# One stage for the memory layer and the expert router, and the expert output biases added one stage later

## The diff under test

`memory_stage` and `route_stage` become one stage, `recall_route_stage`. In turn `c` every engine does chunk `c` of the memory work, the normalisation of chunk `c-1` and the choice and slots of chunk `c-2`. The first and second normalisation constants are computed for each chunk instead of once. The units of `slots` are now seven, the last one a single chunk. The turned rows, the router logits and the ranks no longer alternate between two banks of PSUM each. The bias part moves to the beginning of the grouped stage, in one-chunk steps, with two transposes of 128 columns for a chunk (both halves of the partitions used) instead of four, and with dummy matmuls (`spin`) between; the 64 dummy matmuls with which the grouped stage began are left out. `b2` is loaded twice, to the lower and the upper 64 partitions, and the expert weights are loaded at the merged stage's begin. `xn` lies in the first 64 columns of `qk_rows`.

```diff
-def memory_stage(nc, S, A):
+def recall_route_stage(nc, S, A):
+    UNITS = [(0, 1), (1, 1), (2, 2), (4, 1), (5, 1), (6, 1), (7, 1)]
+    unit_at = {first + chunks - 1: (u, first, chunks) for u, (first, chunks) in enumerate(UNITS)}
...
-def route_stage(nc, S, A):
-    UNITS = [(0, 1), (1, 1), (2, 1), (3, 1), (4, 2), (6, 2)]
...
+            def invert(c):                                   # DVE
+                tiles = slice(c * CH, c * CH + CH)
+                scale_st.start(dve, c)
+                dve.wait_ge(h_rooted, c + 1)
+                scale_st.do(V.reciprocal(S.rstd[:, tiles], S.rstd[:, tiles]))
+                V.scalar_tensor_tensor(nmr[:, tiles], S.stat[:, tiles, 0], -1.0, S.rstd[:, tiles], ALU.mult, ALU.mult
+                                       ).then_inc(scaled, 1)
+                scale_st.end()
...
+            for c in range(NCH + 2):                         # DVE
+                if c < NCH:
+                    mask(c)
+                if 1 <= c <= NCH:
+                    invert(c - 1)
+                if c >= 2:
+                    choose(c - 2)
+                if c < NCH:
+                    measure(c)
+                if c - 2 in unit_at:
+                    slots(*unit_at[c - 2])
+                if c < NCH:
+                    add_out(c)
+                    measure_sum(c)
             sl.mark("routed")
...
+            def turn_x(c):                                   # PE
+                pe.wait_ge(normed, c + 1)
+                if c + 1 < NCH:
+                    pe.wait_ge(combT_copied, c + 2)
+                if c > 0:
+                    pe.wait_ge(xT_copied, c)
...
+            def rank_rows(u, first, chunks):                 # was count(); banks 0 and 1 for all units
                 st.after(pe, "marked", first + chunks - 1)
+                pe.wait_ge(evacuated, 2 * min(first + chunks + 3, NCH))
+                if u > 0:
+                    sl.after(pe, ("ranks taken", u - 1))
...
+            turn_rows(0)                                     # PE
+            score(0)
+            turn_rows(1)
+            for c in range(NCH + 2):
+                if c < NCH:
+                    retrieve(c)
+                if c + 1 < NCH:
+                    score(c + 1)
+                if c < NCH:
+                    project(c)
+                if 1 <= c <= NCH:
+                    turn_x(c - 1)
+                if c - 2 in unit_at:
+                    rank_rows(*unit_at[c - 2])
+                if 1 <= c <= NCH:
+                    router(c - 1)
+                if c + 2 < NCH:
+                    if c - 2 in unit_at:
+                        sl.after(pe, ("ranks taken", unit_at[c - 2][0]))
+                    turn_rows(c + 2)
...
+            for c in range(NCH + 1):                         # ACT
+                if c < NCH:
+                    copy_comb(c)
+                if c >= 1:
+                    normal(c - 1)
+                    copy_x(c - 1)
+                if c < NCH:
+                    root(c)
+                if c + 2 < NCH:
+                    copy_rows(c + 2)
+                if c < NCH:
+                    root_h(c)
...
 def grouped_stage(nc, S, A):
...
+            combine(0)                                       # DVE; comb = hot0 * gate0 + hot1 * gate1
+            for c in range(NCH):
+                if c + 1 < NCH:
+                    combine(c + 1)
+                add_biases(c)                                # h += the two banks of chunk c
+            dve.wait_ge(biased, NCH)
             add_experts(0)
...
-            spin(64)                                         # PE
+            pe.wait_ge(S.b2_in, 32)
+            turn_combs(0)
+            for c in range(NCH):
+                if c + 1 < NCH:
+                    turn_combs(c + 1)
+                biases(c)
+                spin(4, 0)
             turn_x(0)
```

More of the change, by code:

```diff
@@ L948, in memory_stage @@
         stats_f = sb("h_stats", [128, CH, 6])
-        turned = sem("rows_turned")
+        nmr = sb("minus_mean", [128, B])
+        xT = sb("xT0", [D + 1, 2, W])
+        top = sb("top", [128, CH, 8])
+        top_i = sb("top_i", [128, CH, 8], U32)
+        top_f = sb("top_f", [128, CH, 2])
+        both = sb("both", [128, B, E0], BF16)
+        one = sb("one", [128, 1])
+        count = sb("count", [128, E0])
+        held = sb("held", [128, 2, E0])
+        turns = sb("page_turns", [128, E0])
+        added = sb("pages_added", [128, E0])
+        ends = sb("ends", [128, NU, E0])
+        page = sb("page", [128, E0])
+        step = sb("page_step", [128, E0])
+        move = sb("page_move", [128, E0])
+        over = sb("over", [128, E0])
+        base = sb("base", [128, E0])
+        rank = sb("rank", [128, 2 * CH, E0])
+        jump = sb("jump", [128, 2 * CH, E0])
+        slot_m = sb("slot_m", [128, 2 * CH, E0])
+        picked = sb("picked", [128, 2, 2 * CH, E0])
+        slot_f = sb("slot_f", [128, 2, B])
+        past = sb("past", [128, NU, E0])
+        passed = sb("passed", [128, NU])
+        first_slot = sb("first_slot", [128, 1])
+        owner = sb("owner", [128, 1])
+        rows_turned = sem("rows_turned")
         evacuated = sem("turned_copied")
-        scored = sem("scored")
+        matched = sem("scored")
         masks_done = sem("scores_masked")
@@ L959, in memory_stage, with _ @@
         fin_st = Steps(S, sem("h_stat_steps"), 2 * CH)
-        block = ctx.enter_context(nc.Block())
+        h_rooted = sem("h_rooted")
+        scaled = sem("h_scaled")
+        scale_st = Steps(S, sem("h_scale_steps"), 1)
+        normed = sem("x_normed")
+        turned = sem("x_turned0")
+        xT_copied = sem("xT_copied0")
+        routed = sem("router_scored")
+        st = Steps(S, sem("route_steps"), 4 + 4 + 1 + 1 + 2 + 1)
+        ranked = sem("ranked")
+        sl = Steps(S, sem("slot_steps"))
+        exped = sem("gate_exped")
+        owner_turned = sem("owner_turned")
+        scattered = [sem(f"scattered{k}") for k in range(2)]
+        block = ctx.enter_context(nc.Block())
+        @block.sync
+        def _(sp):
+            for half in (0, D):
+                sp.dma_start(S.w1_0[half:half + D, :, :], A["w1_0"].rearrange("e d h -> d e h")).then_inc(S.experts_in, 16)
+                sp.dma_start(S.b2_0[half:half + D, :], A["b2_0"]).then_inc(S.b2_in, 16)
+            sp.dma_start(S.b1_0[:, :], A["b1_0"]).then_inc(S.experts_in, 16)
+            sp.dma_start(S.w2_0[:, :, :], A["w2_0"].rearrange("e h d -> h e d")).then_inc(S.experts_in, 16)
         @block.vector
@@ L967, in mask @@
             def mask(c):
-                dve.wait_ge(scored, c + 1)
+                dve.wait_ge(matched, c + 1)
                 if c > 0:
@@ L1003, in measure_sum @@
-                st.start(dve, c)
+                fin_st.start(dve, c)
                 norm_st.after(dve, "added", c)
                 for k in range(CH):
-                    st.done(V.bn_stats(stats_f[:, k, :], S.h[:, c * CH + k, :]))
+                    fin_st.done(V.bn_stats(stats_f[:, k, :], S.h[:, c * CH + k, :]))
+                fin_st.wait()
+                for k in range(CH):
+                    fin_st.done(V.bn_aggr(S.stat[:, c * CH + k, :], stats_f[:, k, :]))
+                fin_st.mark("measured")
@@ new lines, in measure_sum, with choose @@
+                fin_st.end()
+            def invert(c):
[6 more added lines that the diff above has]
+                scale_st.end()
+            def choose(c):
+                st.start(dve, c)
+                tiles = slice(c * CH, c * CH + CH)
+                dve.wait_ge(routed, c + 1)
+                for k in range(CH):
+                    st.done(V.max(top[:, k, :], S.ps[5][:, E0 * k:E0 * k + E0]))
@@ L1023, in _ @@
-            measure_sum(NCH - 2)
-            add_out(NCH - 1)
-            measure_sum(NCH - 1)
+                    st.done(V.max_index(top_i[:, k, :], top[:, k, :], S.ps[5][:, E0 * k:E0 * k + E0]))
+                st.mark("chosen")
+                st.done(V.tensor_tensor(S.gates[:, 1, tiles], top[:, :, 1], top[:, :, 0], ALU.subtract))
+                st.wait()
+                st.do(V.tensor_copy(top_f[:, :, :], top_i[:, :, 0:2]))
+                for j in range(2):
+                    st.done(V.tensor_tensor(S.hot[:, j, tiles, :], bc(S.iota_free[:, 0:E0].unsqueeze(1), [128, CH, E0]),
+                                            bc(top_f[:, :, j:j + 1], [128, CH, E0]), ALU.is_equal))
@@ new lines, in choose, with slots @@
+                st.wait()
+                st.done(V.tensor_tensor(both[:, tiles, :], S.hot[:, 0, tiles, :], S.hot[:, 1, tiles, :], ALU.add))
+                st.mark("marked")
+                st.end()
+            def slots(u, first, chunks):
+                n = CH * chunks
+                q = slice(CH * first, CH * first + n)
+                now, then = held[:, u % 2, :], held[:, (u + 1) % 2, :]
+                wide = lambda a: bc(a.unsqueeze(1), [128, n, E0])
```

(156 more changed lines are left out.)

357 lines of the change are left out of this document (57 added, 300 removed).

## What the kernel has to compute

```python
# end of the memory layer: a layer norm of what was retrieved, projected, added to the residual
lnx = (combined - mu) / jnp.sqrt(var + 1e-05) * ln_g + ln_b
h = h + (x + (lnx @ out_w + out_b))            # x = layernorm(h)

# first mixture of experts on xf = layernorm(h)
logits = xf @ Wr + br                           # 64 experts
topk_logits, topk_idx = jax.lax.top_k(logits, 2)
gates = jax.nn.softmax(topk_logits, axis=1)
combine = zeros((T, 64)).at[arange(T)[:, None], topk_idx].add(gates)
for e in range(64):
    y = relu(xf @ W1[e] + b1[e]) @ W2[e] + b2[e]
    out = out + combine[:, e:e + 1] * y         # so the biases b2 give combine @ b2
h = h + out
# then the grouped attention on layernorm(h)
```

## Where the time went without the edit

| what | value |
|---|---|
| median of 3 runs | 756.47 us |
| the profiled execution: its own time, its span | 755.7 us, 754.0 us |
| busy: PE, DVE, ACT, POOL | 492.3, 505.5, 234.6, 249.3 us |
| memory stage, 222 to 260 us: PE busy, DVE busy, granted TensorE clock | 32.79, 28.10 us, 0.90 |
| route stage, 260 to 325 us: the same | 26.92, 49.34 us, 0.53 |
| route stage, 325 to 350 us: the same | 4.09, 21.04 us, 0.57 |
| route stage's end, 350 to 370 us: the same | 15.81, 7.20 us, 0.50 |
| experts stage, 400 to 480 us: the same | 71.40, 47.55 us, 0.96 |
| POOL indirect DMAs that scatter (L1322), 64 of them | 63.9 us busy, 999 ns each, 0.30 us between two |
| POOL indirect DMAs that gather (L1778), 64 of them | 62.0 us busy, 969 ns each, 0.30 us between two |

### One profiled run, no edit

One profiled execution on the slowest core, in us unless ns is written; L12 is line 12 of the kernel. 1 busy time (PEld: TensorE's weight loads), 2 busy tenths in 40 slices (PEclk: granted clock), 3 DMA queues, 4 the chain that ended last, 5 costly groups with the idle time before them and its releaser, 6 DMA issues. The chain is left out here.

```text
span 754.0 us, 11878 instructions
## 1 busy us (share of the span) xinstructions
PE 492.3 (65%) x4133; PEld 351.6 (47%) x4134; DVE 505.5 (67%) x1676; ACT 234.6 (31%) x426; POOL 249.3 (33%) x327
## 2 busy tenths in 40 slices
PE   0598599500029653423779998565677768999997
PEld 0366467400027543312668783232344343777676
DVE  4688443499967858787367881376888853576666
ACT  0122132591005252100113330133444544444441
POOL 2122032175900007757445654566562000000000
PEclk9999999855559855565559998967978987999998
DMA  4035000000000096000025551011010000000000
GB/s 174 17 65 223 1 2 1 0 0 0 0 1 1 1 191 172 26 20 24 17 57 133 128 114 36 14 22 22 18 21 9 2 2 0 8 8 8 15 8 15
DMA packets 62169, 29.75 MB, mean 39 GB/s; under 512 B 48187, under 2 KB 59227, under 8 KB 61342
## 3 DMA queue, kind: packets, MB, share of 16 engines
q1 hardware_dynamic: 41118, 20.60, 10.7%
q10 hardware_dynamic: 16896, 4.20, 2.5%
q0 software_dynamic: 4096, 4.20, 2.2%
HBM read 17.44 MB, written 11.54 MB: 38 GB/s over the span
## 5 line engine op out<-in xcount | busy, mean ns | idle before, releaser
L1322 POOL DMA_INDIRECT slot_x<-xn,slot_u x64 | 63.9, 999 | 97.2 <-DVE slot_u L1263 78.3
L1778 POOL DMA_INDIRECT yg<-slot_y,slot_u x64 | 62.0, 969 | 28.7 <-issue 18.2
L2172 PE MATMUL banks<-w,hid 128*128 128x64 f32 x512 | 65.1, 281 | 0.0
L2172 PEld LDWEIGHTS banks<-w,hid 128*128 128x128 f32 x512 | 60.7, 195 | 7.2 <-issue 7.2
L2060 DVE TENSOR_TENSOR parts<-banks,share 128x512 f32<-128x512 f32 x32 | 34.4, 1074 | 36.3 <-PE banks L2172 36.3
L1035 PE MATMUL banks<-ident,qk_rows 128*128 128x128 f32 x32 | 6.1, 322 | 74.7 <-PEq L764 74.7
L1602 POOL COPY w1e<-w 64x128 f32 x128 | 39.4, 308 | 41.0 <-PE banks L1494 24.3
L2232 ACT ACTIVATE hid<-banks,b 128x512 f32<-128x512 f32 x64 | 40.3, 684 | 34.8 <-PE banks L2163 34.8
L1507 PE MATMUL banks<-w2e,hidT 128*128 128x64 f32 x256 | 35.7, 290 | 6.2 <-DVE hidT L1578 6.2
L1035 PEld LDWEIGHTS banks<-ident,qk_rows 128*128 128x128 f32 x32 | 3.9, 159 | 75.7 <-issue 75.0
L1821 PE MATMUL banks<-x3T,qkT 64*128 64x512 f32 (+1 forms) x96 | 30.4, 717 | 12.8 <-DVE h L1739 9.6
(11 more groups left out here) (384 smaller groups left out, 1257.7 us busy)
## 6 DMA issues: line engine op xcount, KB each, us to landing
slot_x<-zeros SPq DMA_DIRECT2D x4, 1024.0 KB, 7.0
w<-in_w SPq DMA_DIRECT2D x2, 2048.0 KB
xs<-slot_x SPq DMA_DIRECT2D x32, 128.0 KB, 2.4
slot_y<-ys ACTq DMA_DIRECT2D x32, 128.0 KB, 1.9
x_bc<-in_x SPq DMA_DIRECT2D x1, 2048.0 KB
idx_bc<-idx_scratch SPq DMA_DIRECT2D x1, 1024.0 KB, 4.7
slot_x<-xn,slot_u POOLq DMA_INDIRECT x64, 2.1
yg<-slot_y,slot_u POOLq DMA_INDIRECT x64, 2.5
```

The source lines that it names most:

```text
L1322: nc.gpsimd.indirect_dma_start(A["slot_x"], bass.IndirectOffsetOnAxis(ap=S.slot_u[:, j, b:b + 1], axis=0), S.xn[:, b, :], None).then_inc(s ...
L1778: nc.gpsimd.indirect_dma_start(yg[:, j, b, :], None, A["slot_y"], bass.IndirectOffsetOnAxis(ap=S.slot_u[:, j, b:b + 1], axis=0)).then_inc( ...
L2172: last = M(y_bank(k)[:, D * e:D * e + D], hid[:, r, e, T * k:T * k + T], S.w2_1[:, e, :], start=False, stop=(e == E1 - 1))
```

## On the chip

New time over old: 1.0054, so slower.

The changed kernel is a little slower: 760.06 us as the median of 20 runs (754.88 to 764.17) against 755.13 us (752.91 to 758.19, 20 runs). The ratio is 1.0054, with a 95% interval from 1.0033 to 1.0076. The profiled execution took 754.9 us (span 753.2 us), the fastest of the 20, so its trace shows where the time moves but not all of the loss.

A forecast was written before the change was run, and what follows sets the result against it. VectorE was taken to bound the two merged stages until the last slots, then GpSimd's scatters. 756.5 - 9 + 6.5 gave 754 us, and a slight lean to better hidden chains 752 us; range 741 to 764 in 8 cases of 10.

The forecast's parts named there:

- the sum of 754: Whole kernel: 756.5 us less 9 for the merge plus 6.5 for the moved biases gives 754 us.
- VectorE would wait in the merged turns, and the last slots come 14 us later: Merged stage: VectorE waits some 2 us a turn, so first mask to last slots takes 134 us instead of 120.
- The 8.5 us of refill: Route stage's begin: the merge removes 8.5 us between the last measured tile and the first MAX8.
- the low clock of the route stage: Merged turns: TensorE gets the route stage's 0.53, not the memory stage's 0.90; VectorE then waits some 2 us a turn.
- Behind the last slots only the last scatters remain: Merged stage's end: 8 scatters at 1.3 us, 2 us to land and the stage change remain behind the last slots.
- The sum of the merge, 9 us gained: Way to the experts: they begin at about 370 to 372 us instead of 379.3, 8 to 9 us gained.
- if the chains hide better: Merged turns: if the chains hide better behind `choose`, the gain is 5 us larger; a slight lean gives 752 us.
- The bias part takes 18 to 20 us, of which 11.9 hide behind the first gather: Grouped stage's begin: eight chunks at about 1.8 us of VectorE work; 6 to 7 us exceed the 11.9 us idle.
- The delay passes on in full, since the second gather waits for the first variance: Grouped stage: GpSimd's second gather waits for VectorE's first variance, so the excess of 6 to 7 us passes on in full.
- The experts stage stays as it is: Experts stage: the sum has no term for its length; only its begin moves, to about 370 to 372 us.
- The slow case, 765 us: TensorE stays at low clock: each turn waits 3 us, biases take 24 us; 0.14 chance of over 1% slower.

## Looking back

### Why the prediction was wrong

The forecast was 752 us, a gain of 4 us on 756.5, and the kernel lost 4 to 5 us (755.1 to 760.1 us, ratio 1.0054). The main cause of the outcome: the merge shortens the way to the experts by 17 us, but the bias part, which had cost the kernel 2.8 us at the route stage's end, costs 10.6 us in front of the first add of the grouped stage, and GpSimd's second gather waits behind that add's variance. With that one wait removed (the second gather issued ahead of it) the changed kernel took 747.5 us, ratio 0.9895; the same edit in the kernel before gained only 0.2%. With the bias part left out it took 744.9 us, ratio 0.9862. With the bias part moved and nothing merged the kernel took 766 to 776 us in four runs, ratio 1.0219 (1.0146 to 1.0292), and 1.014 by the two of them whose clock was the usual one. The merge with the bias part left where it was has not been run. A further 4.3 us went in the experts stage, which ran at the low clock for 27.9 us instead of 16.0.

The steps that failed against the kernel are two: the part of the bias work that stays exposed, put at 6 to 7 us and measured at 10.6, and the experts stage, put at no change and measured at 4.3 us longer. The merge's own step failed too, the other way: put at 8 to 9 us gained, measured at 17. In the profiled run these errors cancel, so that it took 754.9 us, close to the sum of 754, and that is luck. The median lies 5 us above it, which no term of the sum held and no trace of the changed kernel shows. Each step by itself:

- **VectorE would wait in the merged turns, and the last slots come 14 us later.** Wrong. The slots were put at 134 us; from first mask to last slots it took 120.8 us, before 119.8. VectorE's busy time before was given as 98 of 120 us; the trace has 93.7 (98 is the sum of the table's rows from 222 to 350 us), so there was more idle time to fill. The 8.5 us of refill stand in the trace (263.7 to 272.25 us), and 5.54 of them are the wait that the row of the first MAX8 shows. The work grew as forecast in kind (97.4 us after) and the idle time fell from 26.1 to 23.4 us. The chain mask, retrieve, score, project runs mostly beside `choose`: where `measure` waited, in the turns read, it was 1 to 4 us, and in others nothing. I had charged the low clock of the route stage to every turn; the stretch was granted 0.70.
- **Behind the last slots only the last scatters remain.** Right in kind, and here most of the gain lies: the last scatter is issued 9.5 us after the last slots instead of 24. I allowed 2 us and the stage change from there to the experts; in the trace 6.9 us lie between the end of the last scatter's instruction and the first load, and 7.0 with the bias part moved alone. The scatters land after a median of 2.2 us; what takes the other 5 is not shown.
- **The sum of the merge, 9 us gained.** Too small: 17.0 us in the tail. What failed in it is the 134 us for the merged turns: by the forecast's own terms they hold 103 us of VectorE work and 31 of waiting, measured are 97.4 and 23.4. The step from 754 to 752 us, "if the chains hide better", was right in its reason: they hid.
- **The bias part takes 18 to 20 us, of which 11.9 hide behind the first gather.** Right in kind, too low: 22.6 us to the first add, 10.6 exposed instead of 6 to 7. I took 1.8 us of VectorE work for a chunk; it is 1.55 us, but a turn takes 2.68 us, because VectorE also waits in each. The trace shows the chain: the products for chunk c+1 end, TensorE turns them, and only behind them in its queue multiplies chunk c, for which VectorE waits 1.13 us. That another order would overlap them was not tried.
- **The delay passes on in full, since the second gather waits for the first variance.** Right: 15.7 us lie between the first two adds, before and after, and 5.3 us with the gathers reordered.
- **The experts stage stays as it is.** This was assumed without saying it, and it is wrong: 82.9 instead of 78.6 us. TensorE works at 0.50, its level of 1.2 GHz, from the stage's begin until the granted clock rises. That took 16 us in the three traces without the merge (the stage lasted 78.6 to 79.1 us), 28 us in four with it (82.9 or 83.0 us) and 34 us in the other two (85.2 and 85.4 us): the stage's length follows the time at the low clock. Dummy matmuls ahead of the stage did not help (85.4 us, ratio 1.0034), and a kernel that idled through the same tail but had its two stages unmerged took 79.1 us. One of the two longest belongs to a kernel whose only edit lies behind the stage, so part of this differs from run to run. What decides the moment stays open; it took back 4.3 of the 17 us.
- **The slow case, 765 us.** With its own terms, one more us of waiting in each of eight or nine turns and 24 us of biases, it comes to about 768 us. It did not happen: VectorE waited less than before, and the biases took 22.6 us.
- **The rest.** 17.0 less 10.6 and 4.3 would leave a small gain, and the profiled run has one, 0.8 us of span. The median lies 5 us higher. Of the changed kernel's 20 runs nine took 754.9 to 757.6 us (median of their mean clocks 0.806) and eleven 759.4 to 764.2 (0.800). The only trace of a run of that length (761.0 us, a kernel with 20 further dummy matmuls in the grouped stage, whose ratio of 1.0048 is no other) spends 131.3 instead of 126.8 us in the last stage, most of it because the clock falls 15 us instead of 8 before the end. That this is so in the eleven is only inferred. A trace of the kernel before with its gathers reordered has such a last stage too (130.1 us), so the merge is not needed for it; why the changed kernel's median meets it and that of the kernel before does not is open.

The Trainium skill, "TensorE: Matmul & The Clock Gate", Part 1, has the two levels of 1.2 and 2.4 GHz and says that "the default state is throttled, and activity releases the throttle". The levels agree with the traces, where four matmuls of 512 columns took 1.91 us at the low and 1.03 us at the high clock. The rule does not cover what cost time here: in the changed kernel with its gathers reordered, the window below, in the experts stage, shows TensorE busy 20.00 of 20 us at a mean clock of 0.56, and near the kernel's end the clock falls while TensorE is busy throughout.

```profile
379.60:399.60 20.00, 20.00 (x130) 18.91 (x130) 11.06 (x56) 5.38 (x14) 6.97 (x24) 0.56 0.39 87
```

The Trainium skill, "Perfetto Trace Analysis", DMA Instruction — SWDGE (GPSIMD), says that the profiled end of a GpSimd DMA is the end of its descriptors' making and not the data's arrival. The trace agrees: 0.96 us for the instruction of a scatter, 2.2 us to its landing.

### What to carry to other kernels

Work that hides behind another engine's queue is nearly free where it is and can be expensive anywhere else: here it cost 2.8 us in one place and 10.6 us in the other. Before moving work in front of a pipeline's first step, look for the engine that waits for that step before it fetches the next chunk, and take that wait away first; with it gone the same change is 1% faster than the kernel before instead of 0.5% slower, and 0.8% faster than the kernel before with the same wait gone. And when a producer feeds a slow queue chunk by chunk, the size of its last batch and the backlog set the end, not the producer's own finishing time, which here did not move.

### What the runs showed of the hardware

- TensorE's clock stayed at 0.50 for 16 us of the experts stage in three traces with the two stages apart and for 28 or 34 us in six with them merged, under the same instructions in that stage; the stage lasted 79, 83 and 85 us. A high clock just ahead of the stage (0.78 on average in the tail) did not carry over: it fell at the stage's begin and rose at 398 us.
- With TensorE busy 20.00 of 20 us the clock fell to 0.50 near the end of all nine traces, 7 to 16 us before it. Sixteen matmuls with their weights that took 2.00 us then take 3.67 us. In the kernel before with its gathers reordered the fall came 15 us before the end instead of 7, and the last stage took 130.1 instead of 126.4 us.
- A stage that ends in indirect DMAs of GpSimd ends 6.9 us after the last one's instruction, although such a scatter lands after a median of 2.2 us; this was so in the changed kernel and, with 7.0 us, in the one with the bias part moved alone.
